# A fused vision-transformer block: the attention stage's loop over pairs of images written out on all engines

**Profiler page.** One profiled execution on the slowest core, in us unless ns is written; L12 is line 12 of the kernel. 1 busy time (PEld: TensorE's weight loads), 2 busy tenths in 40 slices (PEclk: granted clock), 3 DMA queues, 4 the chain that ended last, 5 costly groups with the idle time before them and its releaser, 6 DMA issues. The chain is left out here.

```text
span 1972.3 us, 38372 instructions
## 1 busy us (share of the span) xinstructions
PE 1823.6 (92%) x12324; PEld 1270.2 (64%) x12324; DVE 1414.0 (72%) x4191; ACT 748.1 (38%) x1800; POOL 1012.6 (51%) x709
## 2 busy tenths in 40 slices
PE   6887689999999999999999999999639999999997
PEld 3444356666666666666666666666428888888886
DVE  7888826777777787777876777777647677655654
ACT  5666523333323333333333233333214434444443
POOL 0000047677777777777767777777412222344443
PEclk8778789999999999999999999999869999999999
DMA  8999730001000000001000000000055555676662
GB/s 345 409 393 390 279 104 16 30 22 32 30 27 27 29 27 30 26 29 33 27 26 30 27 27 29 27 32 15 23 173 184 192 171 195 191 242 227 204 213 72
DMA packets 135249, 226.98 MB, mean 115 GB/s; under 512 B 35454, under 2 KB 103815, under 8 KB 135022
## 3 DMA queue, kind: packets, MB, share of 16 engines
q1 hardware_dynamic: 118862, 203.90, 29.8%
q0 software_dynamic: 14928, 20.88, 3.2%
q10 hardware_dynamic: 1360, 1.00, 0.2%
HBM read 180.53 MB, written 37.28 MB: 110 GB/s over the span
## 5 line engine op out<-in xcount | busy, mean ns | idle before, releaser
L953 POOL TENSOR_TENSOR att_swapped<-att_swapped,att_sin_t 128x784 f32<-128x784 f32 x192 | 355.7, 1852 | 410.2 <-ACT att_swapped L863 409.4
L961 POOL TENSOR_TENSOR att_rot<-att_rot,att_swapped 128x784 f32<-128x784 f32 x192 | 355.5, 1852 | 70.1 <-DVE att_rot L1039 64.7
L666 PE MATMUL pj<-att_x,att_wqk 128*128 128x392 f32 x768 | 298.8, 512 | 9.9 <-DMA att_sin_t<-in_c_sin 9.9
L863 ACT ACTIVATE att_swapped<-pj 128x784 f32<-128x784 f32 x192 | 158.0, 823 | 374.0 <-PE pj L674 295.7
L1714 POOL DMA_INDIRECT out<-ffn_y,ffn_token x112 | 113.8, 1016 | 282.8 <-DVE ffn_y L1466 262.7
L736 PEld LDWEIGHTS s_bank<-att_rot 64*128 64x128 f32 (+1 forms) x3072 | 211.5, 162 | 60.2 <-issue 12.3
L1685 ACT ACTIVATE ffn_hid<-ffn_h,ffn_b 128x256 f32<-128x256 f32 x336 | 134.9, 474 | 280.7 <-PE ffn_h L1597 279.4
L1610 PE MATMUL ffn_o<-ffn_w,ffn_hid 128*128 128x192 f32 x1344 | 229.2, 327 | 0.0
L1049 DVE TENSOR_TENSOR att_sm<-s_bank,att_mask 128x528 f32<-128x528 f32 x192 | 135.8, 707 | 121.5 <-PE s_bank L736 116.5
L1610 PEld LDWEIGHTS ffn_o<-ffn_w,ffn_hid 128*128 128x128 f32 x1344 | 217.0, 190 | 0.6 <-issue 0.3
L1039 DVE TENSOR_TENSOR att_rot<-pj,att_cos_t 128x784 f32<-128x784 f32 x192 | 186.1, 969 | 42.5 <-ACT att_swapped L863 36.7
(11 more groups left out here) (167 smaller groups left out, 2757.8 us busy)
## 6 DMA issues: line engine op xcount, KB each, us to landing
tok_patches<-in_patches SPq DMA_DIRECT2D x98, 768.0 KB, 8.8
ffn_w<-in_w SPq DMA_DIRECT2D x112, 576.0 KB, 4.8
att_x<-xT SPq DMA_DIRECT2D x32, 392.0 KB, 2.8
ffn_rows<-dispatched SPq DMA_DIRECT2D x56, 196.0 KB, 2.7
h_rows<-tok_hs SPq DMA_DIRECT2D x98, 96.5 KB, 8.3
att_hres<-h_rows SPq DMA_DIRECT2D x32, 193.0 KB
ffn_b<-in_b SPq DMA_DIRECT2D x56, 96.0 KB, 5.3
ffn_fix_rows<-dispatched SPq DMA_DIRECT2D x24, 196.0 KB, 2.5
```

The costliest lines, as they stand in the source:

```text
L666: ins = pe.matmul(out(side), lhs(side, slice(0, 128), 1 - side, side), rhs(side, slice(0, 128), 1 - side, side), start=first, stop=not first)
L863: act.activation(swapped[:, n % 2].rearrange("p t i n -> p t (i n)"), pj[QK_SLOT[n]][:, ::-1, 0:2 * N], ACT.Copy).then_inc(qk_swapped, 1)
L953: pool.tensor_tensor(swapped[:, n % 2], swapped[:, n % 2], sin_t[:, n % 2].unsqueeze(2).broadcast_to([128, 2, 2, N]), ALU.mult).then_inc(q ...
L961: pool.tensor_tensor(dst, dst, swapped[:, n % 2], ALU.add).then_inc(qk_rotated, 1)
```

**Starting point.**

| | before |
|---|---|
| median time (lowest, highest) | 1974.2 us (1973.91, 1977.31) |
| the profiled execution: its own time, its span | 1974.09 us, 1972.3 us |
| granted PE clock over the span | 0.954 |
| PE busy | 1823.6 us (92%) |
| DVE busy | 1414.0 us (72%) |
| POOL busy | 1012.6 us (51%) |
| ACT busy | 748.1 us (38%) |
| instruction queues | 99 packets, 1.18 MB |
| instructions counted | 38372 |

**Reference program.**

```python
h = tokenizer(x)                       # one decode matrix for each of 196 patches, 3 channels merged
# attention, for each of 64 images, T = 196, 6 heads of 128 (q, k) and 64 (v)
Q, K, V = X @ Wq, X @ Wk, X @ Wv       # X = layernorm(h)
Q, K = _xpos(Q, 1.0), _xpos(K, -1.0)
scores = einsum('bihd,bjhd->bhij', Q, K) * DQK ** -0.5 * _decay_mask(T)
out = einsum('bhij,bjhv->bihv', scores, V)
# group norm over (64 channels, T) of each head, times silu(X @ Wg), times Wo
h = h + normed * gate @ Wo
h = h + expert_ffn(layernorm(h))       # 8 experts, capacity 1.25, top-1, scaled by probability
```

**Patch.** The loops over rounds become Python loops at build time on all five engines: `r` is then a number, each engine's instructions for rounds 2 to 15 stand one after another in its program, and every count that is waited for is a constant. The bookkeeping of `Chain` across rounds is no longer called. The order of the work on each engine, the buffers and the semaphores stay.

```diff
-            with sp.Fori(1, PAIRS // 2 - 1) as r:
+            for r in range(1, PAIRS // 2 - 1):
                 for par in range(2):
                     sp.wait_ge(g_made, r * 4 + par * 2)
...
             pe.wait_ge(ones_made, 1)
-            for r in range(2):
-                for par in range(2):
-                    pair(r, par)
-            with pe.Fori(2, PAIRS // 2) as r:
+            for r in range(PAIRS // 2):
                 for par in range(2):
                     pair(r, par)
...
-            for r in range(2):
-                for par in range(2):
-                    pair(r, par)
-            with act.Fori(2, PAIRS // 2) as r:
+            for r in range(PAIRS // 2):
...
-            for r in range(2):
-                for par in range(2):
-                    pair(r, par)
-            with pool.Fori(2, PAIRS // 2) as r:
+            for r in range(PAIRS // 2):
...
-            for r in range(2):
+            for r in range(PAIRS // 2):
                 for par in range(2):
                     pair(r, par)
-            with dve.Fori(2, PAIRS // 2) as r:
-                chain.enter(r - 2, PER_ROUND)
-                for par in range(2):
-                    pair(r, par)
-            chain.leave(PAIRS // 2 - 2)
```

More of the change, by code:

```diff
@@ L1275, in _ @@
                         scratch[2][:, 0:NG * E].rearrange("p (g e) -> p g e", e=E), count, groups)
-PER_ROUND = 60
 def experts(nc, a, z_dram, limits_dram, prob, groups, out):
```

**Outcome.** New time over old: 0.9982, so close to no change.

With the loops written out the kernel takes 1971.15 us (median of 20 runs, 1969.06 to 1974.67), against 1974.71 us for the kernel before (median of 20, 1971.62 to 1978.87): 3.56 us less, ratio 0.9982 with a 95% interval of 0.9975 to 0.9989.

A forecast was written before the change was run, and what follows sets the result against it. TensorE was taken to bound the attention stage, only its wait for VectorE's tile able to shrink. 3.9 us plus 0.34 us, together 4.2 us, took 1974.2 to 1970.0 us; forecast 1970.7 us, 8 in 10 between 1965.5 and 1976.5 us.

The forecast's parts named there:

- the sum of its terms: Attention stage: 27 looped pairs times (0.525 - 0.38) is 3.9 us, plus 0.34 us at the entry, together 4.2 us.
- TensorE sets the pace and only its waits count: Attention stage: TensorE busy 35.45 of 36 us; the rest of a pair costs the same, so only the wait can shrink.
- the wait of pair 3, written out ahead of the loop, tells the wait of all pairs: Second value-projection product: pair 3 waited 0.38 us, looped pairs 0.55 and 0.50 us; 27 pairs give 3.9 us.
- chained links against computed values: VectorE stretch before the straightened q/k tile, where chained links wait against computed values; TensorE waits behind it, no separate size.
- the whole stretch of chained links on VectorE counts: VectorE's stretch of chained links ahead of the q/k tile was named as what TensorE's wait lies behind; no separate size.
- The other side, that code passed once is brought in all the time and stalls every pair by 0.2 us: Every pair waits 0.72 us in place of 0.525; 5.5 us in all, 1979.7 us; slower by over 0.2% had 0.13.
- the 0.34 us that the prediction counted as gained at the entry: First looped pair, which waited 0.72 us: writing out gains 0.34 us there, on top of the 3.9 us.
- The step from 4.2 down to 3.5 us, a discount for a next wait: TensorE's next wait may take up part of the gain, and pair 3 is one sample: 1970.7 in place of 1970.0 us.

**Why the prediction held.**

The kernel was forecast at 1970.7 us, with the sum of its terms at 1970.0 us, and took 1971.15 us. From a kernel before at 1974.2 us that was a forecast gain of 3.5 us, and of 4.2 us by the terms; the measured gain is 3.56 us, from 1974.71 us.

**That TensorE sets the pace and only its waits count: right.** In a pair of images TensorE waits once, at a value product, for the straightened q/k tile of VectorE. Writing out all engines but VectorE removed the jumps and computed waits of four engines and took 1975.09 us against 1975.11 us. VectorE's busy time fell by 6.2 us over the span, which by itself says nothing: what counts is TensorE's wait, which fell from 14.8 to 10.7 us in total.

**That the wait of pair 3, written out ahead of the loop, tells the wait of all pairs: right.** It was 0.38 us there, and it is 0.38 or 0.39 us in nearly every pair after. The starts are 35.84 us apart, the sum of 0.38 us and the 35.46 us that the rest of a pair took before.

**The main cause of the gain, which the prediction named only as "chained links against computed values": two small instructions behind a wait.** Ahead of the straightening of the tile, VectorE waits for its own row statistics. In the loop this wait sat on the register instruction that computes another wait's count, and a semaphore instruction followed. The register instruction started 0.04 us behind the end of the statistics, the semaphore instruction 0.09 us later, and the straightening 0.06 us after that: 0.19 us together. Written out, the straightening starts 0.03 us behind that end. With VectorE alone written out the kernel took 1972.27 us against 1975.11 us, which is the gain within the noise (ratio 0.9983, 0.9982 for all engines). With all loops kept and only the order of the waits exchanged, so that these instructions come first, it took 1972.52 us, ratio 0.9986, and TensorE's wait fell to 0.38 to 0.40 us from the second looped pair on (0.61 us in the first). Both were moved at once, so no run shows what either costs alone. The Trainium skill, "Perfetto Trace Analysis", section "Sequencer Loop", says that the sequencer executes a control instruction in its microcode, where it pushes an engine instruction on into a queue, and there it waits. The exchange of the waits agrees with it, the 0.19 us of idle time ahead of the straightening having gone.

**That the whole stretch of chained links on VectorE counts: only its last piece did.** Ahead of the row statistics the written-out VectorE also saves register work, and none of it reaches TensorE. From the start of the expert-probability sum to the start of the row statistics VectorE took 1.97 us before and takes 1.98 us after, though it starts its small product sooner there (0.43 us behind that sum's start in place of 0.56 us). This product of 128x32 elements is held by a GpSimd addition, the second cause worth knowing, and ends when that ends. Timelines of POOL and DVE after, the usual case:

```profile
657.93 1.85 POOL L955 TENSOR_TENSOR att_rot<-att_rot,att_swapped 128x784 f32<-128x784 f32 x1 [0.74 <-DVE att_rot L1030]
```

```profile
658.20 1.65 DVE L1158 TENSOR_TENSOR prob<-att_chosen,att_row 128x32 f32<-128x32 bf16 x1
```

and one pair in which DVE came 0.02 us ahead of POOL:

```profile
1271.54 1.89 POOL L955 TENSOR_TENSOR att_rot<-att_rot,att_swapped 128x784 f32<-128x784 f32 x1 [1.04 <-DVE att_rot L1030]
```

```profile
1271.52 0.21 DVE L1158 TENSOR_TENSOR prob<-att_chosen,att_row 128x32 f32<-128x32 bf16 x1
1271.63 1.13 DVE L1128 BATCH_NORM_STATS2 att_lst<-att_row 128x6 f32<-128x192 f32 x4
```

0.21 us in place of 1.65 us, and in that pair PE did not wait at all: the next value product came 35.31 us behind the one before. Register work saved ahead of such a stop is lost in it; only what was saved behind it reached PE. The Trainium skill, "SBUF — State Buffer", section "SBUF: two separate sides", has a VectorE operation with two SBUF inputs and a GpSimd operation that reads SBUF take one shared port pair exclusively: whichever starts first has it, and the other waits. These rows agree.

**The other side, that code passed once is brought in all the time and stalls every pair by 0.2 us: it did not come about.** The instruction queues moved 2.30 MB in place of 1.18 MB, and only one pair waited long. At 519.10 us the wait was 0.70 us, and the same pair had 0.70 us with VectorE alone written out. Timeline of DVE after, ahead of this wait:

```profile
517.34 0.18 DVE L1131 BATCH_NORM_AGGREGATE att_row<-att_lst 128x2 f32<-128x6 f32 x1
517.73 0.31 DVE L1131 BATCH_NORM_AGGREGATE att_row<-att_lst 128x2 f32<-128x6 f32 x3 [0.20 <-issue]
```

and before, in the first looped pair, which waited 0.72 us:

```profile
411.01 0.62 DVE L1140 BATCH_NORM_AGGREGATE att_row<-att_lst 128x2 f32<-128x6 f32 x4 [0.16 <-DVE att_lst L1137]
```

The four aggregations, usually 0.38 to 0.40 us, lose about 0.2 us in both. So this gap is not the loop's entry as such: written out, it came three pairs later, and with it the 0.34 us that the prediction counted as gained at the entry were spent again. The Trainium skill, "Runtime: NRT & Kernel Launch", section "Instruction fetch mechanics", has a taken branch stall when its target isn't in the window that the engine holds. By that rule the loops could have cost more than their waits. Here the queue that TensorE's loop weighs on moved 0.75 MB with the loop and 1.62 MB without, so its body was not brought in again at each pass. The jump cost nothing that shows: the pairs were 35.98 us apart on average with TensorE looped or written out, as long as VectorE looped.

**Why 3.56 and not 4.2 us: in the stage the gain is all there, and behind it the matter is open.** From pair 3's value product to pair 31's it took 1010.22 us before and 1007.32 us after, 2.90 us less. One pair in it, in which TensorE stops for 2.2 us, took 1.5 us more than before, at a mean granted clock of 0.58 from 1041 to 1044 us, behind the stop, and so mostly at the lower of the two levels, 1.2 GHz; before, the clock stayed at 1.00 there. That is not the change's: with VectorE looped and the others written out the same pair was as slow, at a clock of 0.54. Without it the gain in the stretch is 4.4 us: 3.8 us from the usual pairs, 0.35 us at the entry less 0.3 us for the one long wait, and 0.5 us from the one pair without a wait.

The step from 4.2 down to 3.5 us, a discount for a next wait that would take over part of the gain, did not come about: no next wait of TensorE showed. That 3.5 us lies so near to 3.56 us is luck.

Behind pair 31 the profiled execution after loses time again: to the last small product of the stage it took 53.0 us before and 56.0 us after. About 1.4 us of this went at a granted clock of 0.59 from 1400 to 1404 us, behind a stop of 1.4 us. Then TensorE idles for 10 us and the clock falls (0.50 from 1420 to 1430 us), and a dozen products took 4.06 us that took 2.27 us before. They took 4.25 us with VectorE alone written out and 4.11 us with the waits exchanged, but 2.27 us with VectorE looped and the others written out. So in these five traces, one execution of each kernel, the slow form goes with the shorter wait. With the straightening moved ahead it was 2.27 us with loops and 4.08 us without, so it does not follow from the wait alone. Whether the change brings it about is open; runs of one kernel differ by up to 5.6 us among 20.

**What stayed unused.** The wait itself, not its last 0.15 us, was the larger sum: with the straightening placed ahead of the row statistics the looped kernel took 1955.25 us against 1976.01 us, and there writing out changed 957.34 us of the stage to 957.24 us.

**What to carry to other kernels.**

Ask of a hardware loop which register and semaphore instructions stand behind a semaphore wait on the way to the engine that sets the pace; compute all counts first and wait for the latest event last. In this kernel the loop then cost as little as written-out code, within the noise (ratios 0.9986 and 0.9983). Pairs written out ahead of a loop are a ready sample of what writing out the rest brings: compare the wait of the last one with the loop's. If a whole wait remains, moving the awaited operation ahead of work that nobody waits for is worth more than thinning the instructions before it.

**What the runs showed of the hardware.**

- A VectorE product of 128x32 elements took 0.21 us when it started 0.02 us before a GpSimd addition, and 1.65 us when that addition was already running; it ended with the addition.
- From the end of an aggregation to the start of the VectorE operation that waited for it, it took 0.03 us when the operation itself carried the wait, and 0.19 us when a register instruction carried it and a semaphore instruction followed.
- TensorE's one longer stop is tied to the work, not to time or loops. It came in the same pair in all seven kernels, between 1029 and 1045 us, at 2.2 to 2.5 us. In that pair the fourth of GpSimd's indirect DMA issues comes 2.8 to 3.1 us after the end of the third, and not 0.30 us as in other pairs, and the addition that TensorE then waits for takes 2.85 us in place of 1.85. Timeline of POOL before:

```profile
1029.55 1.11 POOL L968 DMA_INDIRECT dispatched<-att_row,att_slot_i  x1 [0.30 <-issue]
1030.97 0.99 POOL L968 DMA_INDIRECT dispatched<-att_row,att_slot_i  x1 [0.30 <-issue]
1034.78 1.12 POOL L968 DMA_INDIRECT dispatched<-att_row,att_slot_i  x1 [2.83 <-DVE att_rot L1039]
```

What held that issue was not tried.
